# Dense rows and transposes in the opening of an embedding, attention and expert kernel, with its weight preparation moved ahead of the scores

**Trace summary.** How to read it: one execution, slowest core, us unless ns; L and a number is a source line. 1 busy time by engine, 2 the same in 40 slices (tenths; PEclk the granted TensorE clock), 3 DMA queues, 4 the chain that set the end, 5 groups by cost and what they waited for, 6 DMA issues and landing times.

```text
span 89.0 us, 1830 instructions; the slowest of 8 cores (88.5 to 89.0 us)
## 1 busy us (share of the span) xinstructions
PE 79.0 (89%) x514; PEld 50.4 (57%) x514; DVE 71.2 (80%) x319; ACT 57.7 (65%) x138; POOL 45.8 (51%) x107
## 2 busy tenths in 40 slices
PE   4999999899999999999999999999999897788300
PEld 3745888666539857896455949787525342242000
DVE  4266767999935586879999989989999998999760
ACT  2335242986999999922969969705598968557200
POOL 5680005405074362158330220088799989999870
PEclk9999999999999999999999999999999999999965
DMA  0219600000000000000000000000000300001411
GB/s 26 42 20 254 186 15 0 11 0 0 0 0 0 0 0 11 0 4 0 0 0 0 11 0 0 0 0 0 0 0 7 118 0 0 4 0 62 174 59 59
DMA packets 3469, 2.37 MB, mean 27 GB/s; under 512 B 482, under 2 KB 3072, under 8 KB 3460
## 3 DMA queue, kind: packets, MB, share of 16 engines
q1 hardware_dynamic: 3450, 2.25, 8.4%
q10 hardware_dynamic: 10, 0.01, 0.0%
HBM read 1.21 MB, written 1.05 MB: 25 GB/s over the span
## 4 chain that ended last, share of the span: by engine, by line
PE 37%; DVE 29%; POOL 13%; ACT 10%; issue 6%; POOLq 1%; DVEq 0%; ACTq 0%
DVE acc L1237 11%; PE ps_o L542 9%; PE ps_s L526 5%; POOL half_sums L1609 4%; PE ps_b L364 4%; ACT th L802 3%; POOL out_sb L1625 3%; ACT y_odd L838 2%; DVE acc L1226 2%; POOL rstd L1568 2%; ACT probs L811 2%; PE ps_y L469 2%; PE ps_y L376 2%; PE ps_a L490 2%; PE ps_o L490 2%
## 5 line engine op out<-in xcount | busy, mean ns | idle before, releaser
L542 PE MATMUL ps_o<-u,probs 128*128 128x129 f32 x128 | 15.9, 277 | 0.2 <-ACT probs L811 0.2
L542 PEld LDWEIGHTS ps_o<-u,probs 128*128 128x128 f32 x128 | 15.1, 192 | 1.2 <-ACT probs L811 0.7
L838 ACT ACTIVATE y_odd<-ps_y,combine_y 128x128 f32<-128x128 f32 x40 | 11.5, 374 | 5.4 <-PE ps_y L607 4.2
L1237 DVE SCALAR_TENSOR_TENSOR acc<-ps_y,combine_y,acc 128x128 f32<-128x128 f32 x40 | 13.8, 345 | 0.6
L802 ACT ACTIVATE th<-ps_s,unscale 128x512 f32<-128x512 f32 x16 | 10.4, 690 | 2.2 <-PE ps_s L526 2.1
L1609 POOL TENSOR_TENSOR half_sums<-y_odd 128x512 f32<-128x512 f32 (+1 forms) x9 | 10.4, 1153 | 0.2 <-ACT y_odd L838 0.2
L607 PE MATMUL ps_y<-expert_hi,h2T_hi 128*128 128x512 f16 x20 | 7.6, 378 | 1.1 <-DVE acc L1237 0.8
L1237 DVE SCALAR_TENSOR_TENSOR acc<-ps_s,combine_y,acc 128x128 f32<-128x128 f32 x24 | 8.3, 345 | 0.2
L811 ACT ACTIVATE probs<-th 128x1024 f32<-128x1024 f32 x8 | 8.2, 1053 | 0.1
L1561 POOL TENSOR_TENSOR rstd<-var,minus_half 128x4 f32<-128x4 f32 x4 | 4.1, 1017 | 6.9 <-DVE var L1081 6.7
L607 PE MATMUL ps_y<-expert_hi,h2T_lo 128*128 128x512 f16 x20 | 7.6, 379 | 0.0
(11 more groups left out here) (254 smaller groups left out, 185.7 us busy)
## 6 DMA issues: line engine op xcount, KB each, us to landing
out_dram<-out_sb SPq DMA_DIRECT2D x3, 256.0 KB, 2.3
expert_w<-in_L_ffn_expert_w_dram SPq DMA_DIRECT2D x1, 512.0 KB, 5.9
beta_w<-in_L_ffn_beta_w_dram SPq DMA_DIRECT2D x1, 512.0 KB, 7.0
out_dram<-out_sb SPq DMA_DIRECT2D x2, 128.0 KB, 1.7
attn_w<-n_attention_weights_dram SPq DMA_DIRECT2D x1, 64.0 KB, 2.7
emb<-in_L_tok_emb_weight_dram SPq DMA_DIRECT2D x1, 56.0 KB
conv<-n_L_tok_conv_weight_dram ACTq DMA_DIRECT2D x1, 1.0 KB
emb<-in_L_tok_emb_weight_dram SPq DMA_DIRECT2D x1, 6.5 KB
```

The lines of the kernel that those rows point to most:

```text
L542: last = nc.tensor.matmul(o, probs[b % 2][:, t, s * P:(s + 1) * P], u1[b][:, t, 0:D + 1], start=(t == 0), stop=(t == J - 1))
L838: last = nc.scalar.activation(y_odd[i // 2 % 4][:, i % 2, n, :], y, ACT.Copy, scale=combine_y[b][:, j, HE + n:HE + n + 1])
L1237: nc.vector.scalar_tensor_tensor(acc[b][:, j, :], y_slot(b, j)[0][0][:, e * D:(e + 1) * D], combine_y[b][:, j, e:e + 1], acc[b][:, j, :], ...
```

**Starting point.**

| what | value |
|---|---|
| time, median of 3 runs | 91.48 us (91.43 to 92.09) |
| the profiled execution's own time | 90.77 us |
| its span, slowest core | 89.0 us (all cores 88.5 to 89.0) |
| PE busy | 79.0 us, 89% |
| VectorE (DVE) busy | 71.2 us, 80% |
| ScalarE (ACT) busy | 57.7 us, 65% |
| GpSimd (POOL) busy | 45.8 us, 51% |
| chain that ended last, by engine | PE 37%, DVE 29%, POOL 13%, ACT 10%, issue 6% |

**Computes.**

```python
def tok(y, emb, conv):            # emb [125,128], conv [128,1,2], both fake-quantized by their max-abs
    e = fake_quant(emb)[clip(y, 0)] * (y >= 0)
    return relu(depthwise_conv(pad(e), fake_quant(conv)))          # two taps
def attn(u, w):                   # per sequence, 512 x 128
    scores = tanh((u @ w) @ u.T)
    return softmax(scores) @ u
def ffn(x, ins, gate_w, expert_w, expert_b, gamma_w, beta_w, rmod_w):   # 8 experts, top 2
    probs = softmax(x @ gate_w + mean(ins @ rmod_w))
    combine = top2_weights(probs)
    gam = mean(ins @ gamma_w.T);  bet = einsum('nh,ehd->ed', ins, beta_w) / 16
    mod = gam * (x @ expert_w + expert_b) + bet
    return sum_over_experts(combine * mod)
h = tok(x, ...)
h = h + attn(layernorm(h), attention_weights)
h = h + ffn(layernorm(h), ...)
```

**Modification.** The row of tokens that TensorE spreads over the partitions has 128 partitions, 124 of them zero, where it had 4. Products of one fp32 column with an identity become transposes. The steps of conv and embedding are found separately. The number of matmuls on zeros falls from 21 to 18, and they stand in other places. Centring of gate, maxima of gate, expert and bias weights, and the bias products use `ps_o`; centring of the experts stays in `ps_y`. One half of the experts and the bias products are called ahead of the first projection, the other half ahead of the first scores, and the gate's among the scores. The first attended values wait for the gate weights and the bias scale to have left `ps_o`. The calls of all four engines are reordered, to the end of their lists; the cut diff shows the order up to the first attended values.

```diff
--- before.py
+++ after.py
@@ -142,7 +142,7 @@
             return [sb(f"{name}{i}", shape, dt) for i in range(n)]
 
         y = sb("y", [B, S], i32)
-        y_row = sb("y_row", [B, S], fp16)
+        y_row = sb("y_row", [P, S], fp16)
         off = sets("off", [P, S], fp16, 2)
         onehot = sets("onehot", [P, S + 1], fp16)
         h1 = sets("h1_", [P, J, D], fp32)
...
             def spread_rows(b):
 
-                pe.wait_ge(ident16_made, 1)
+                if b == 0:
+                    pe.wait_ge(ident16_made, 1)
+                    pe.wait_ge(rows_made, 1)
                 if b >= 2:
 
                     pe.wait_ge(onehot_ready[b - 2], 1)
-                elif b == 1:
-
-                    pe.wait_ge(taps_split, 1)
-                pe.wait_ge(rows_made, 1)
-                nc.tensor.matmul(ps_y[b % 2][0:V, :], ident16[0:B, b:b + 1].to_broadcast([B, V]), y_row[:, :],
+                nc.tensor.matmul(ps_y[b % 2][0:V, :], ident16[:, b:b + 1].to_broadcast([P, V]), y_row[:, :],
                                  start=True, stop=True).then_inc(rows_mm, 1)
 
             def turn_conv():
@@ -381,19 +381,19 @@
                 pe.wait_ge(one_made, 1)
                 pe.wait_ge(loaded["conv"], 16)
                 for k in range(2):
-                    last = nc.tensor.matmul(ps_y[1][:, k:k + 1], conv[:, k:2 * D:2], one[:, :], start=True, stop=True)
+                    last = nc.tensor.transpose(ps_o[0][:, k:k + 1], conv[:, k:2 * D:2], one[:, :])
                 last.then_inc(conv_mm, 1)
 
             def spread_conv_max():
                 pe.wait_ge(ident_made, 1)
                 pe.wait_ge(conv_max_found, 1)
-                nc.tensor.matmul(ps_s[0][:, 0:P], conv_max[:, :].to_broadcast([P, P]), ident[:, :],
-                                 start=True, stop=True).then_inc(conv_max_mm, 1)
+                nc.tensor.transpose(ps_s[0][:, 0:P], conv_max[:, :].to_broadcast([P, P]), ident[:, :])\
+                  .then_inc(conv_max_mm, 1)
 
             def spread_emb_max():
                 pe.wait_ge(emb_max_found, 1)
-                nc.tensor.matmul(ps_o[1][:, 0:V], emb_max[0:V, :].to_broadcast([V, P]), ident[0:V, 0:V],
-                                 start=True, stop=True).then_inc(emb_max_mm, 1)
+                nc.tensor.transpose(ps_o[1][:, 0:V], emb_max[0:V, :].to_broadcast([V, P]), ident[0:V, 0:V])\
+                  .then_inc(emb_max_mm, 1)
 
...
             def spread_weight_max():
 
-                pe.wait_ge(means_out, 2)
+                pe.wait_ge(h_relu, 4)
                 pe.wait_ge(weight_max_found, 2)
                 for n in range(2):
-                    last = nc.tensor.matmul(ps_y[0][:, n * P:(n + 1) * P],
-                                            weight_max[:, n + 1:n + 2].to_broadcast([P, P]), ident[:, :],
-                                            start=True, stop=True)
+                    last = nc.tensor.transpose(ps_o[0][:, n * P:(n + 1) * P],
+                                               weight_max[:, n + 1:n + 2].to_broadcast([P, P]), ident[:, :])
                 last.then_inc(weight_max_mm, 1)
 
...
             def centre_gate():
 
                 pe.wait_ge(centre_made, 1)
-                pe.wait_ge(gam_ready, 1)
-                nc.tensor.matmul(ps_y[1][:, 0:E], centre[:, :], gate_w[:, :], start=True, stop=True)\
+                pe.wait_ge(scales_ready, 1)
+                nc.tensor.matmul(ps_o[0][:, 2 * P:2 * P + E], centre[:, :], gate_w[:, :], start=True, stop=True)\
                   .then_inc(gate_mm, 1)
 
             def centre_experts(half):
-                pe.wait_ge(loaded["expert"], 16)
-                pe.wait_ge(centre_made, 1)
                 if half:
 
-                    pe.wait_ge(gate_ready, 1)
+                    pe.wait_ge(gam_ready, 1)
                 else:
-
-                    pe.wait_ge(scales_ready, 1)
+                    pe.wait_ge(loaded["expert"], 16)
+                    pe.wait_ge(centre_made, 1)
+
+                    pe.wait_ge(means_out, 2)
                 es = slice(half * HE, (half + 1) * HE)
                 nc.tensor.matmul(ps_y[half][:, :], centre[:, :], expert_w[:, es, :], start=True, stop=True)\
                   .then_inc(expert_mm, 1)
@@ -464,17 +463,17 @@
                 pe.wait_ge(mean_masked, 1)
                 pe.wait_ge(loaded["beta"], 16)
                 pe.wait_ge(loaded["bias"], 16)
-                pe.wait_ge(expert_hi_done, 2)
+                pe.wait_ge(h_relu, 6)
                 for e in range(E):
-                    nc.tensor.matmul(ps_y[0][:, 0:D], mean_of[:, e * P:(e + 1) * P], beta_w[:, e, :], start=(e == 0), stop=False)
+                    nc.tensor.matmul(ps_o[1][:, 0:D], mean_of[:, e * P:(e + 1) * P], beta_w[:, e, :], start=(e == 0), stop=False)
                 pe.wait_ge(gam_ready, 1)
-                nc.tensor.matmul(ps_y[0][:, 0:D], gam_of[:, :], expert_b[:, :], start=False, stop=True)\
+                nc.tensor.matmul(ps_o[1][:, 0:D], gam_of[:, :], expert_b[:, :], start=False, stop=True)\
                   .then_inc(bias_mm, 1)
 
             def spread_bias_max():
                 pe.wait_ge(bias_max_found, 1)
-                nc.tensor.matmul(ps_y[0][:, 0:P], bias_max[:, :].to_broadcast([P, P]), ident[:, :],
-                                 start=True, stop=True).then_inc(bias_max_mm, 1)
+                nc.tensor.transpose(ps_o[1][:, D:D + P], bias_max[:, :].to_broadcast([P, P]), ident[:, :])\
+                  .then_inc(bias_max_mm, 1)
 
...
             def attend(b, s):
-                pe.wait_ge(exp_done, (b + 1) * J // 2)
+                if s == 0:
+                    pe.wait_ge(exp_done, (b + 1) * J // 2)
                 if s % 2 == 0:
                     if b == 0:
 
-                        pe.wait_ge(h_relu, 4 + s // 2 * 2)
+                        pe.wait_ge((gate_ready, bias_scaled)[s // 2], 1)
                     else:
 
                         pe.wait_ge(h2_done, (b - 1) * 2 + 1 + s // 2)
...
             pe.wait_ge(warm_made, 1)
 
-            keep_warm(ps_b, 6)
+            keep_warm(ps_b, 7)
             turn_conv()
-            keep_warm(ps_b, 2)
+            keep_warm(ps_b, 3)
             spread_conv_max()
-            spread_emb_max()
+            keep_warm(ps_b, 1)
             spread_rows(0)
-            keep_warm(ps_b, 4)
-            spread_taps()
             spread_rows(1)
             keep_warm(ps_b, 1)
+            spread_emb_max()
+            keep_warm(ps_b, 2)
+            spread_taps()
+            keep_warm(ps_b, 2)
             spread_attn_max()
             spread_rows(2)
             embed(0)
+            spread_rows(3)
             embed(1)
-            spread_rows(3)
-            keep_warm(ps_b, 8)
+            keep_warm(ps_b, 2)
             embed(2)
+            instruction_means()
+            embed(3)
+            mean_products()
+            centre_experts(0)
             turn_u1(0)
-            embed(3)
-            instruction_means()
+            bias_products()
             project(0)
-            mean_products()
-            spread_weight_max()
+            centre_experts(1)
+            turn_u1(1)
             scores(0, 0)
             scores(0, 1)
-            turn_u1(1)
+            spread_bias_max()
+            spread_weight_max()
+            scores(0, 2)
+            project(1)
+            scores(0, 3)
             centre_gate()
-            scores(0, 2)
-            scores(0, 3)
-            centre_experts(0)
-            centre_experts(1)
-            project(1)
+            scores(1, 0)
+            turn_u1(2)
+            scores(1, 1)
             attend(0, 0)
             attend(0, 1)
             attend(0, 2)
             attend(0, 3)
-            turn_u1(2)
-            scores(1, 0)
-            scores(1, 1)
+            project(2)
...
@@ -770,7 +775,7 @@
 
             def relu(b):
                 if b == 0:
-                    act.wait_ge(table_ready, 1)
+                    act.wait_ge(h_scaled, 1)
                 act.wait_ge(h_mm, b + 1)
                 halves = 1 if b else 2
                 for half in range(halves):
@@ -845,66 +850,66 @@
             relu(0)
             relu(1)
             relu(2)
+            means_copy()
+            relu(3)
             attn_out()
             u1_hi(0)
             norm_1(1)
-            means_copy()
             p_hi(0)
-            relu(3)
+            norm_1(2)
+            u1_hi(1)
             tanh(0, 0)
             tanh(0, 1)
-            u1_hi(1)
             exp(0, 0)
+            p_hi(1)
             tanh(0, 2)
             tanh(0, 3)
             exp(0, 1)
-            p_hi(1)
-            experts_hi(0)
-            norm_1(2)
-            experts_hi(1)
             u1_hi(2)
             tanh(1, 0)
             tanh(1, 1)
+            exp(1, 0)
+            norm_1(3)
+            p_hi(2)
             h2_hi(0)
             tanh(1, 2)
             tanh(1, 3)
-            exp(1, 0)
             exp(1, 1)
+            u1_hi(3)
```

(232 more changed lines are left out.)

80 lines of the change are left out of this document (31 added, 49 removed).

**Outcome.** The edit saved 4.3% of the run time.

The changed kernel takes 87.56 us (87.08 to 88.07) against 91.46 us before: 3.9 us less, a ratio of 0.9565, 95% interval 0.9492 to 0.9638. The profiled execution took 87.58 us, with a span of 85.9 us on the slowest core, against 90.77 and 89.0 us. One execution of a later run, of 95.83 us, in which all four cores of a die ran at a granted clock of 0.83 to 0.86, is left out of that run's ratio.

A forecast was written before the change was run, and what follows sets the result against it. PE's single list was taken to bound the kernel up to about 60 us, then VectorE. Gains of 1.8 and about 1 us, less about 0.7, made some 2.1 us: 89.4 us, range 87.4 to 91.3.

The forecast's parts named there:

- The preparation: Experts' and bias preparation, 1.88 and 2.03 us, moves from between scores and routing to the opening; about 1 us delays the first projection.
- The pace: In the opening, PE's faster matmul rate comes before the two embeddings, four groups at 0.45 us each, saving 1.8 us.
- the transposes: Products of fp32 columns with an identity become transposes, saving some tenths of a us, as in the weight maxima's 0.71 us.
- The last term: From the later part to the end, about 0.7 us is given back to VectorE's full stretch and the reordered tail.
- opening, preparation and end: Forecast sum: 1.8 us from PE's earlier rate, about 1 us from preparation and transposes, less about 0.7 us at the end.
- The way to the other side: Strongest slower case: slow embeddings, first scores 1.5 us later, attended values waiting for gate weights; 92.9 us, slower given 0.16.

**Why the prediction was right, and why the gain was nearly twice its size.**

The forecast was 89.4 us, a gain of 2.1 us, within 87.4 to 91.3 us; 87.56 us, a gain of 3.9 us, was measured, just inside the range. That it is inside is in part luck. In every execution two or three cores ended late, which the forecast did not have. In the profiled one the last core ended 1.6 us behind the slowest of the six early ones (85.9 against 84.3 us), because its tokens landed late. With all cores early the time would be about 86.0 us, an estimate from these spans, and below the range.

**Main cause.** The gain has two parts of about 2 us each, and the second protects the first. A fuller opening, with the token row spread from 128 partitions instead of 4, brings PE's full pace forward: that opening alone, put into the old kernel with PE's wait filled by matmuls on zeros, took 89.62 us, 1.7 us less than the kernel before by the medians and 2.2 us by the ratio of 0.9763. The preparation moved ahead of the scores, with the reordered calls, gives the rest, and at the same time does the filling with useful work. Without any filling the new opening gave nothing: 92.11 us against 91.20, because PE's granted clock fell to 0.50 on some cores after PE had stood idle 1.00 us for the normed rows and 0.34 us for a one-hot tile.

**The pace, forecast as four groups of embedding matmuls at 0.45 us each, 1.8 us.** Right, and somewhat small. With only the dense rows taken back from the changed kernel, eight embedding matmuls took 1.06 us again, on most cores in all of the first four groups, and the kernel took 90.01 us, 2.45 us more. The forecast doubted that the pace would rise ahead of the first embedding; it did on seven of eight cores. On the slowest core the tokens landed late, PE idled 0.81 us for them, and the pace rose behind the first embedding's two groups; that core ended at 85.9 us where the early ones ended at about 84.0. The dense rows do not do it by themselves: put alone into the old kernel they brought the pace ahead of the first group on one core only.

The Trainium skill, on its page "TensorE: Matmul & The Clock Gate", section "What's actually happening", says that "the default state is throttled, and activity releases the throttle". The durations agree in that PE begins at half its later pace: the first group of embedding matmuls takes 1.04 us in the kernel before, and 0.61 us on the seven cores of the changed one on which the pace has risen by then. When it rises differs here from kernel to kernel: on core 0 PE was busy for 8.81 of the first 10 us before and its pace rose at about 11 us, and for 8.16 us after, where it rose at about 5 us.

**The preparation, said to gain about 1 us together with the transposes, and to give 0.7 us back to VectorE's full stretch and the reordered end of the lists.** The last term is the one that was wrong: that stretch gained 1.7 us. On core 7, whose tokens were late in none of these kernels, the marks are these, with before, the new opening with its wait filled, and the whole change in turn: first projection at 17.73, 15.21 and 16.81 us; first attended values at 25.72, 23.20 and 25.67; first experts at 43.09, 40.77 and 40.21; end at 88.5, 86.4 and 83.9 us. So the preparation delays the first projection by 1.6 us, where the forecast had 1, and the attended values by 2.5. By the first experts that is repaid with 0.56 us over. From there to the end the stretch takes 45.4, 45.6 and 43.7 us. In the forecast's terms, opening, preparation and end, 1.8 + 1 - 0.7 = 2.1 us were forecast, and 2.3 + 0.6 + 1.7 = 4.6 us were measured on this core. The shorter end goes with the reordered calls and not with the preparation's place: with the preparation of experts and bias put back in the changed kernel, and matmuls on zeros in the places left, it takes 43.85 us. VectorE has 39.7 us of work in it in the old order and 38.1 to 38.3 in the new one. The forecast had said that work drawn ahead shortens this stretch, and then booked it as a loss.

**What its place is worth.** With the preparation of experts and bias put back to its old places in the changed kernel, it took 93.62 us. With the emptied places filled by matmuls on zeros of the same length, 91.95 us. So in the new order 1.7 us of its place is the clock, and 4.4 us is the work itself: between the first scores and the first experts PE is busy for 24.5 of 25.6 us instead of 19.9 of 20.7, and the experts' centring and the bias products, 4.5 us, make nearly all of the difference. These 4.4 us are the price of the old place in the new order, which was made for the new place; they are not a share of the 3.9 us gained.

**The way to the other side.** It had the pace stay low through both embeddings, the preparation delay the first scores by 1.5 us, and the attended values wait for the gate's weights. The delay is there, 2.2 us against the new opening without the preparation (19.53 against 17.29 us), but the other two did not come. What the runs showed is another way, which the forecast missed: the pace rises early and falls again, and then the new opening without the preparation gains nothing.

**What stays open.** What the reordered calls would give without the moved preparation, and what the preparation would give in the old order: neither was run. Nor were the transposes run alone. The weight maxima went from 0.71 to 0.38 us, and with the dense rows taken back the first embedding still starts at 8.04 us instead of 9.30 on core 7, so that the transposes and the new order of the opening are worth up to 1.3 us at that point. Why the clock falls on some cores and not on others of the same program is not shown, nor why some cores get their tokens late.

**What to carry to other kernels.**

When an opening is made faster, look at the wait that follows it: the next engine's chain now ends later than PE's work, and behind a wait of 1.00 us there some cores lost the pace just won. Fill that wait with work that has to be done anyway, and judge by the spans of all cores, since one core that falls or gets its input late sets the time. A matmul over a few partitions can be made dense with zero rows at the price of one memset (0.27 us of VectorE here). When work is moved, compare the busy time of the full engine between two marks: here PE's own work made 4.6 of 4.9 us, although VectorE waited 3.9 us at once in the same stretch.

**What the hardware showed.**

- The granted clock fell where PE was not idle for long: in the new opening alone behind waits of 1.00 and 0.34 us with short matmuls between them, and on some cores only, for the same program. On one core the fall lasted some 6 us and cost about 3 us (89.3 against 86.2 us).
- The column of the granted clock reads 1.00 in the first 10 us of every profiled run, although a group of eight embedding matmuls there takes 1.06 us and later 0.61; where the column reads 0.50, matmuls of 512 columns take 0.63 us and otherwise 0.38. The half pace of the start is read from durations, not from the column.
- Matmuls on tiles of zeros held the granted clock at 1.00 through waits that had cost it (14 of them in one kernel, 39 in another).
- One 8 KB load of tokens was late by about 1.4 us on two of eight cores of the changed kernel (on the slowest GpSimd began on them at 4.4 us, on the early ones at 3.0). It was late on one core of the kernel before too, which still ended with the others, at 89.0 us: there PE first uses the tokens at about 5.2 us, in the new opening at 4.1, so that the delay now shows in the end.
